# A chain of eight layers on one core: X loaded by batches ahead of the first attention's weights, and stored chunk by chunk from the last network

## The diff under test

X is now loaded inside the block of the gated attention: the first sequence (two chunks) ahead of the weights, the other three behind them. The vector engine waits for the first sequence ahead of the statistics of chunk 0, and for the other three ahead of those of chunk 2. The last network gets the store: as soon as a chunk's sum is in X, its four tiles are issued as one transfer of 256 KB. The block that loaded X keeps only GpSimd's part, and the block that stored X is gone.

```diff
-def ternary_ffn(nc, res, tag, w):
+def ternary_ffn(nc, res, tag, w, store=False):
...
         with nc.Block() as block:
+            @block.sync
+            def _(sp):
+                if store:
+                    TPB = res.L // P
+                    for k in range(NCH):
+                        t = k * TPC
+                        sp.wait_ge(x_ready, k + 2)
+                        sp.dma_start(res.out[t // TPB].rearrange("(t p) d -> p t d", p=P)[:, t % TPB:t % TPB + TPC, :], X[:, t:t + TPC, :]).then_inc(res.x_out, 16)
+                    sp.wait_ge(res.x_out, 16 * NCH)
+
             @block.vector
...
             @block.sync
             def _(sp):
+                def load_x(b, arrived):
+                    sp.dma_start(X[:, b * TPB:(b + 1) * TPB, :], res.x_dram[b].rearrange("(t p) d -> p t d", p=P)).then_inc(arrived, 16)
+
+                load_x(0, res.first_in)
                 for t, name in ((wqf[:, 0:D], "Wq"), (wqf[:, D:2 * D], "Wf"), (wi[:, :], "Wi")):
                     sp.dma_start(t, ins["L0_attn_a_" + name]).then_inc(loaded, 16)
...
+                for b in range(1, NB):
+                    load_x(b, res.rest_in)
                 sp.wait_ge(loaded, 16 * LOADS)
+                sp.wait_ge(res.rest_in, 16 * (NB - 1))
...
+                dve.wait_ge(res.first_in, 16)
                 norm_statistics(norm, dve, 0, x(0))
...
                             if v == 0 and more:
+                                if first and c == 0:
+                                    dve.wait_ge(res.rest_in, 16 * (NB - 1))
                                 norm_statistics(norm, dve, k + 2, x(k + 2))
...
         with nc.Block() as block:
-            @block.sync
-            def _(sp):
-                for b in range(B):
-                    sp.dma_start(X[:, b * L // P:(b + 1) * L // P, :],
-                                 x_dram[b].rearrange("(t p) d -> p t d", p=P)).then_inc(x_in, 16)
-                sp.wait_ge(x_in, 16 * B)
-
             @block.gpsimd
...
-                 lambda: ternary_ffn(nc, res, "ffn7", f)]
+                 lambda: ternary_ffn(nc, res, "ffn7", f, True)]
...
-        with nc.Block() as block:
-            @block.sync
-            def _(sp):
-                for b in range(B):
-                    sp.dma_start(out[b].rearrange("(t p) d -> p t d", p=P), X[:, b * L // P:(b + 1) * L // P, :]).then_inc(x_out, 16)
-                sp.wait_ge(x_out, 16 * B)
```

More of the change, by code:

```diff
@@ L2067, in build_program @@
         res.minus_half = g.sb("minus_half", [P, 16])
-        x_in, w_in, id_ready, x_out = g.sem("x_in"), g.sem("w_in"), g.sem("id_ready"), g.sem("x_out")
+        res.x_dram, res.out = x_dram, out
+        res.first_in, res.rest_in, res.x_out = g.sem("first_in"), g.sem("rest_in"), g.sem("x_out")
+        id_ready = g.sem("id_ready")
+        w_in = g.sem("w_in")
         f = Res()
```

## The program it belongs to

```python
x = L0_attn_a_hidden_states                      # (4, 1024, 128)
x = x + gated_linear_attention(_layernorm(x))    # softmax(x@Wq), softmax(x@Wf), x@Wi, a scan over the tokens, @Wo
x = x + experts(_layernorm(x))
x = x + softmax_attention(_layernorm(x))         # 16 heads, causal
x = x + experts(_layernorm(x))
x = x + rope_attention(_layernorm(x))
x = x + ternary_ffn(_layernorm(x))
x = x + alibi_attention(_layernorm(x))           # 16 heads, causal
x = x + ternary_ffn(_layernorm(x))
return x

def ternary_ffn(x):                              # 128 -> 512 -> 512 -> 512 -> 128
    h = silu((x @ w1.T) * s1) * ((x @ w2.T) * s2)
    h = gelu((h @ h1.T) * sh1)
    h = gelu((h @ h2.T) * sh2)
    return (h @ w3.T) * s3
```

## The kernel as it stood

| | |
|---|---|
| median of 3 runs | 2810.59 us (2809.94 to 2810.6) |
| profiled execution | 2808.73 us, span 2807.0 us |
| PE busy | 2463.7 us, 88% of the span |
| DVE busy | 1360.9 us, 48% |
| ACT busy | 1186.3 us, 42% |
| mean granted TensorE clock | 0.931 |
| SP's wait for X in the first block | 5.2 us |
| the queue that loads and stores data | 131.18 MB, 15.3% of 16 engines' span |

### Its profile

The page is one execution under the profiler, slowest core; times in us unless marked ns, Lnnn a source line. Parts: engine busy times, 40 slices in busy tenths (PEclk is TensorE's granted clock), DMA queues, the critical chain, the costliest instruction groups (busy, mean ns, idle before and its releaser), DMA issues. The chain is left out here.

```text
span 2807.0 us, 37599 instructions
## 1 busy us (share of the span) xinstructions
PE 2463.7 (88%) x14088; PEld 1233.5 (44%) x14196; DVE 1360.9 (48%) x2943; ACT 1186.3 (42%) x2196; POOL 424.3 (15%) x406
## 2 busy tenths in 40 slices
PE   4885698999999999995646899987999999979998
PEld 2654543443443443433524445543444444335554
DVE  4884265555555555523256211127877778511110
ACT  2224363444444444453400333336566666733332
POOL 3556340000000000002533000026000000000000
PEclk8995798999999999997667999998999999989999
DMA  1003273121121121003130000014111111000001
GB/s 41 1 0 122 80 229 115 52 79 58 54 81 57 56 81 57 24 24 119 44 102 0 0 0 0 0 19 146 37 56 48 49 40 49 8 10 0 0 0 30
DMA packets 125970, 138.00 MB, mean 49 GB/s; under 512 B 32165, under 2 KB 83138, under 8 KB 125048
## 3 DMA queue, kind: packets, MB, share of 16 engines
q1 hardware_dynamic: 120824, 131.18, 15.3%
q0 software_dynamic: 4992, 4.74, 0.6%
HBM read 94.26 MB, written 40.99 MB: 48 GB/s over the span
## 5 line engine op out<-in xcount | busy, mean ns | idle before, releaser
L1593 DVE TENSOR_REDUCE sma_table<-bank 128x4 f32<-128x512 f32 x576 | 377.6, 688 | 361.2 <-PE bank L1575 274.3
L1668 ACT ACTIVATE sma_probs<-bank 128x512 f32<-128x512 f32 x576 | 324.1, 597 | 478.0 <-PE bank L1654 329.2
L1593 DVE TENSOR_REDUCE smb_table<-bank 128x4 f32<-128x512 f32 x576 | 367.8, 687 | 110.4 <-PE bank L1575 83.4
L1668 ACT ACTIVATE smb_probs<-bank 128x512 f32<-128x512 f32 x576 | 316.0, 599 | 174.9 <-PE bank L1654 109.6
L1684 PE MATMUL bank<-sma_probs,sma_vs 128*64 128x512 f32 (+3 forms) x1536 | 319.8, 509 | 4.3
L208 ACT ACTIVATE ffn_act<-bank,g_sh 128x512 f32<-128x512 f32 x128 | 88.0, 687 | 387.6 <-PE bank L263 387.6
L162 DVE SCALAR_TENSOR_TENSOR ffn_act<-bank,g_s,ffn_gate 128x512 f32<-128x512 f32 x64 | 48.0, 751 | 402.0 <-ACT ffn_gate L200 383.3
L1575 PE MATMUL bank<-smb_ks,smb_qs 84*128 84x512 bf16 (+2 forms) x896 | 229.0, 307 | 15.7 <-DVE smb_table L1593 8.8
L1651 PE MATMUL bank<-sma_qs,sma_ks 74*128 74x512 bf16 (+3 forms) x768 | 233.0, 333 | 9.5 <-DMA sma_qs<-sma_m 5.4
L1651 PE MATMUL bank<-smb_qs,smb_ks 86*128 86x512 bf16 (+3 forms) x768 | 230.5, 330 | 8.3 <-DMA smb_qs<-smb_m 3.7
L1575 PE MATMUL bank<-sma_ks,sma_qs 72*128 72x512 bf16 (+2 forms) x896 | 227.5, 305 | 3.8 <-DVE sma_table L1593 3.6
(11 more groups left out here) (271 smaller groups left out, 3518.3 us busy)
## 6 DMA issues: line engine op xcount, KB each, us to landing
sma_work<-sma_r SPq DMA_DIRECT2D x64, 256.0 KB
sma_vs<-sma_v SPq DMA_DIRECT2D x12, 1024.0 KB, 10.4
sma_qs<-sma_q SPq DMA_DIRECT2D x64, 144.0 KB
sma_ks<-sma_k SPq DMA_DIRECT2D x64, 144.0 KB
smb_qs<-smb_q SPq DMA_DIRECT2D x64, 144.0 KB
smb_ks<-smb_k SPq DMA_DIRECT2D x64, 144.0 KB
sma_v<-sma_probs SPq DMA_DIRECT2D x3, 2048.0 KB, 9.8
sma_v<-sma_work SPq DMA_DIRECT2D x3, 2048.0 KB, 11.7
```

The source lines that it names most:

```text
L1593: nc.vector.tensor_reduce(out, src, AX.X, ALU.max).then_inc(m_taken, 1)
L1668: nc.scalar.activation(probs[:, g % NPB, n * 512:(n + 1) * 512], psS[(first_unit(g) + n) % NS][:, :], ACT.Exp).then_inc(p_ready, 1)
```

## Timing with the edit

The kernel needs nearly the same time, 0.37% less.

| | before | after |
|---|---|---|
| median, 8 runs each | 2809.78 us (2803.51 to 2810.72) | 2798.29 us (2793.93 to 2803.73) |
| ratio, 95% interval | | 0.9963 [0.9952, 0.9975] |
| profiled execution | 2808.73 us, span 2807.0 us | 2799.49 us, span 2797.5 us |
| first statistics start | 11.16 us | 6.12 us |
| first logits start | 18.88 us | 13.84 us |

The ratio is a gain of 0.37%, that is 10.4 us (7 to 13.5). The eight runs of the kernel after lie up to 9.8 us apart.

A forecast was written before the change was run, and what follows sets the result against it. Tensor engine work, 88% of the span, was to stay untouched, with savings only at the two ends. 5.3 + 6.1 = 11.4 us, less 1 for mixing, gave 2810.6 - 10.4 = 2800.2 us; range 2796 to 2805.

The forecast's parts named there:

- The tail: End of the kernel, last sum to span end: 9.9 us was to become 3.3 us, with seven of eight chunks stored earlier.
- the estimate of 1.5 us for the completion and the cleanup: End of the kernel, after the last chunk's data: completion, closing and the cleanup that now follows were put at 1.5 us.
- The 0.5 us put aside: End of the kernel: perhaps 0.5 us taken off the 6.6 us saved there, leaving 6.1 us in the sum.
- The first statistics: Start of the kernel: vector engine begins near 5.9 us instead of 11.16 us, after a first batch of 0.52 MB; 5.3 us saved.
- Weights and the other batches: Start of the kernel: weights in by 8 to 9 us, everything by about 14 us, ahead of the needs at 18.88 and 27.56 less 5.3.
- Mixing of the transfers: Start of the kernel: mixed transfers may delay the first batch by 1 or 2 us; 1 us was subtracted.
- The start's 5.3 us: Start of the kernel: the 5.3 us saved before the first statistics was counted in full in the total gain.
- The strongest way to the other side: Tensor engine: 0.4% less granted clock over 2463.7 us busy costs 10 us, about 2813 us; chance of slower 0.03.

## Looking back

### Why the prediction was right, and the step it missed

The forecast was 2800 us (2796 to 2805); the median is 2798.29 us, 0.37% under the kernel before, which is a gain of 10.4 us (7 to 13.5). The main cause is that X's transfers no longer stand alone at either end of the program. At the end, 9.90 us from the last sum to the end of the span became 3.15 us; at the start, the first statistics moved from 11.16 to 6.12 us.

- *The tail was to save 6.6 us less perhaps 0.5.* It saved 6.75. With the store changed alone the span shrank from 2807.0 to 2800.2 us with its last sum at the same 2797.05 us. With every store held until the last sum, inside the same block, 9.66 us stood behind the sum. So the overlap of seven chunks is worth 6.5 us, and the removed block with the finer split of the stores 0.24 us. Of the parts, 0.8 us to the first data measured 0.9 us, 0.9 us of data measured 1.1 us, and the estimate of 1.5 us for the completion and the cleanup measured 1.2 us; they were summed as 3.3 us, though they add up to 3.2. The 0.5 us put aside was not lost beyond that, but a cost of the end does show in it: 1.2 us behind the last data, where the kernel before had 0.7 us.
- *The first statistics were to start near 5.9 us, 5.3 us earlier.* They started at 6.12 us, 5.04 us earlier; over the four traces with the new load at 5.99 to 6.12 us. They wait for a first sequence of 0.52 MB instead of all 2 MB, and no longer for the end of the block that loaded X, some 0.6 us of the 5.04.
- *Weights and the other batches were to arrive ahead of their needs.* They did: the idle time ahead of the first logits is 0.72 us in both traces and named as issue, and all transfers were over at 14.5 us with chunk 2 read at 22.79 us. Issued behind all of X, the weights hold the logits until 14.51 us instead of 13.84, so there the margin is gone, but the time (2798.54 us) does not show it.
- *Mixing of the transfers might delay the first batch by 1 or 2 us; 1 us was taken off for it.* This did not happen: 6.12 us is 0.2 us later than forecast, and with the weights issued behind all of X it is 6.11 us.
- *The start's 5.3 us were to reach the end whole.* This step failed in the traces. The sum carried the lead at the first statistics through 2.8 ms unchanged. In the change it was 5.04 us there and 2.97 us at the last sum but one of the first attention (206.45 us before, 203.48 after); over the four traces with the new load it was 2.8 to 4.4 us at that row. At the last sum in X it was 0.1 to 6.4 us in single traces, 3.7 us in the mean of four against two. The loss lies in the first 64 us: 0.27 us up to the first chunk's maxima (the vector engine's reduction over the logits), 0.85 us up to the second's and 0.86 us up to the third's; from there to the attention's sum the six traces agree within 0.13 us. That attention leaves the tensor engine idle between short bursts, and its clock moves between 1.2 and 2.4 GHz; in the change it was at 1.2 GHz for longer there: four matmuls took 3.62 us at 32.00 us, where the same four took 3.24 us with the load changed alone, and at full clock four such matmuls took 1.88 us at 37.50 us. The 1 us put down to mixing happened to stand in for this loss, so the sum came out near for a reason that it did not have, which is luck.
- *The strongest way to the other side was a lower granted clock, 0.4% of it.* The mean clock of the six traces is 0.930 to 0.935, with no order by kernel, and the two that lack a stretch at 1.2 GHz (0.935 for the change, 0.931 for the one with all stores late) stand a little too high. It goes with the scatter only loosely: of the 27 runs of the kernel before, the slowest (2815.91 us) had 0.929 and the fastest (2804.41 us) 0.935, but one at 0.936 took 2808.06 us. It has not turned against the change.

By the Trainium skill, "TensorE: Matmul & The Clock Gate", section "HAM oscillation", gaps between bursts of matmuls make the clock fall to 1.2 GHz, and the next burst pays for it. The trace agrees: behind a window of 4 us in which the kernel after had matmuls for 1.51 us, the granted clock was 0.50 from 44 to 48 us, and four matmuls that took 1.88 us at 37.50 us took 3.92 us at 43.61 us.

What stays open is how much of the start's saving the whole time keeps. With the load changed alone the gain was 7.0 us (4.5 to 9.6), which fits the 5 us of the first statistics, while the 4.4 us that its own trace had left behind the attention lie at the lower bound; with the store changed alone it was 8.7 us (5.9 to 11.2), which fits the 6.75 us of the tail. Together that is 15.7 us, where both changes at once gave 10.4 us (7 to 13.5). The tail's 6.75 us with 3 or with 5 us of the start, 9.7 or 11.8 us, both lie in that last interval, so the times don't decide whether the loss in the attention lasts to the end. I take the rest for the scatter of single runs, up to 11.5 us in the kernel before, but have not shown it. Why the clock rose later in the change was not tested: no run set it.

### What to carry to other kernels

When a kernel keeps its data on chip, look at its two ends by themselves: the time from the last result to the end of the span against the time of one piece's store, and the start of the first instruction against the arrival of the piece that it reads. Both are read to a few tenths of a microsecond from one trace, though total times scatter by 10 us. The saving at the end was kept whole here, 6.75 us with the store changed alone and with both changes; one at the start has to pass every layer that follows, so check the lead at a row behind the first of them. And where the record of the clock and the lengths of equal matmuls disagree, go by the matmuls.

### What the runs showed of the hardware

The same layers, instruction for instruction, took 2586.64 to 2592.61 us between two fixed sums in four traces: 6 us of scatter, as much as one end of the program has to give. The kernels with only the load and only the store changed, whose first statistics differ by 4.85 us, had the same granted clock in all seven 4 us windows compared when one was shifted by 4.53 us; the kernel with both changes, which starts like the first of them, did not.

The record of the granted clock can lack a stretch. Two of the six traces say 1.00 from 20 to 36 us, while four matmuls of 128x512 took 3.62 us there, as long as four such at 54.92 us at a granted 0.50, and nearly twice the 1.88 us of four at 37.50 us.

The queue's issue rows are longer than an issue: the first transfer of X took 0.45 us to issue, the three behind it 4.79 us, and eight stores of 256 KB 5.96 us. In the kernel with the weights behind all of X, the first 64 KB weight transfer took 1.74 us of the queue instead of 0.56 us. Behind large transfers an issue itself takes longer, and whatever the engine is to issue next waits for it.
